# First and last stage of a 16-stage cross-attention: the order of chunks and heads

## The edit

In the stages 0 and 15 the steps take the 13 chunks of heads 0 to 3 of the stage and then the 13 chunks of heads 4 to 7; the other 14 stages are as they were. Of stage 0's preparation, the items that only the second half needs (`max` 32 to 63, `shift` 1, `spread` 2 and 3) move from the prologue into slots 0 to 42 of stage 0, and the preparation of stage 1 moves to slots 24 to 92 there, with its last part as before. In the last stage the first half's copy, `den`, reciprocals, normalisation and its part of `proj` are issued inside the stage, from step 14 on, and the second half's stand behind it. The work as a whole is the same but for one more addition of `proj` results. Selected parts of the diff:

```diff
     CONTEXT_ITEMS = 4
     PREP = [sum(map(len, prep_slots(g))) - 4 for g in range(2)]
+    SPLIT = (0, STAGES - 1)
+    MOVED = 34
+
+    def where(c, j):
+
+        return (j // NC, j % NC) if c in SPLIT else (j % 2, j // 2)
+
+    def adds_with(c, j):
+
+        if c in SPLIT:
+            return j + 1 if j == 0 else j if j <= NC else j - 1
+        return j + 1 if j < 2 else j - 1
 
     def first_use(c):
 
-        n = PREP[0]
+        n = PREP[0] - (MOVED if c == 0 else 0)
         for s in range(c):
             n += (TAIL if s else 0) + (PREP[(s + 1) % 2] if s + 1 < STAGES else 0)
-        return n
+        return n + (2 if c == STAGES else 0)
 
     PER_TURN = first_use(5) - first_use(1)
     assert PER_TURN % BANKS == 0
...
@@ -183,14 +195,50 @@
 
         slots = [[] for _ in range(SLOTS)]
         if tail:
-            slots[3].append(("den", 0))
-            slots[7].append(("den", 1))
+            slots[3].append((c, "den", 0))
+            slots[7].append((c, "den", 1))
             for i in range(8):
-                slots[RECIP[i]].append(("recip", i))
-            slots[PROJ].append(("proj", 0))
-        if prep:
-            slots = [a + b for a, b in zip(slots, prep_slots((c + 1) % 2))]
+                slots[RECIP[i]].append((c, "recip", i))
+            slots[PROJ].append((c, "proj", 0))
+        if c == 0:
+
+            for m in range(32):
+                slots[33 * m // 32].append((-1, "max", 32 + m))
+            slots[35].append((-1, "shift", 1))
+            for i in range(2):
+                slots[40 + 2 * i].append((-1, "spread", 2 + i))
+            late, early = [], []
+            for n, slot in enumerate(prep_slots(1)):
+                for kind, i in slot:
+                    (late if kind in ("shift", "diag", "spread") or n >= MAX_END else early).append((n, kind, i))
+            for n, (_, kind, i) in enumerate(early):
+                at_slot = 24 + 2 * n if n < 4 else 33 + (n - 4) * (MAX_END - 33) // (len(early) - 4)
+                slots[at_slot].append((c, kind, i))
+            for n, kind, i in late:
+                slots[n].append((c, kind, i))
+        elif prep:
+            slots = [a + [(c, *item) for item in b] for a, b in zip(slots, prep_slots((c + 1) % 2))]
+        if c == STAGES - 1:
+
+            slots[60].append((STAGES, "den", 0))
+            for i in range(4):
+                slots[64 + 2 * i].append((STAGES, "recip", i))
+            slots[90].append((STAGES, "proj", 0))
         return numbered(slots, first_use(c))
+
+    def prologue_items():
+
+        items = [("cT", i) for i in range(3)] + [("cxT", 3)] + [("mask", i) for i in range(4)]
+        items += [("q", i) for i in range(2)]
+        vs = [("v", i) for i in range(NC)]
+        items += [vs.pop(0), vs.pop(0)]
+        for m in range(32):
+            items.append(("max", m))
+            if m % 4 == 3:
+                items.append(vs.pop(0))
+        items += [("shift", 0), ("diag", 0), ("diag", 1), ("q", 2), ("spread", 0), ("spread", 1), ("q", 3)]
+        items += vs
+        return numbered([[(-1, *item) for item in items]], 0)[0]
...
+            def normalise_half(i):
+
+                pool.wait_ge(recip_done, 8 * (STAGES - 1) + 4 * (i + 1))
+                pool.wait_ge(pv_free, 2 * (STAGES - 1) + i + 1)
+                cols = slice(i * 2 * S, (i + 1) * 2 * S)
+                nc.gpsimd.tensor_tensor(outT[:, cols], outT[:, cols], rden[:, cols], ALU.mult).then_inc(norm_done, 1)
+
             def body(it, c):
-                for j in range(2, STEPS):
-                    half = den[:, (j % 2) * 4 * S:(j % 2 + 1) * 4 * S]
-                    if j < 4:
-
-                        so_far = probs[:, buffer(c, j - 2), :]
+                for j in range(STEPS):
+                    h, chunk = where(c, j)
+                    if chunk == 0:
+                        continue
+                    half = den[:, h * 4 * S:(h + 1) * 4 * S]
+                    if chunk == 1:
+
+                        so_far = probs[:, buffer(c, j - (1 if c in SPLIT else 2)), :]
                         if c > 0:
...
                         so_far = half
-                        pool.wait_ge(den_added, at(it, 4 * (STEPS - 2), c * (STEPS - 2) + j - 3))
+                        before = adds_with(c, j - (1 if c in SPLIT else 2))
+                        pool.wait_ge(den_added, at(it, 4 * (STEPS - 2), c * (STEPS - 2) + before))
                     pool.wait_ge(probs_done, steps_of(it, c, j + 1))
                     nc.gpsimd.tensor_tensor(half, so_far, probs[:, buffer(c, j), :], ALU.add).then_inc(den_added, 1)
                     if c > 0 and j == NORM_STEP:
                         normalise(it, c)
+                    if c == STAGES - 1 and j == 20:
+                        normalise_half(0)
 
             stages(pool, body)
-            normalise(None, STAGES)
+            normalise_half(1)
...
                 elif kind == "den":
 
-                    pe.wait_ge(den_added, at(it, 4 * (STEPS - 2), c * (STEPS - 2) - 1 + i))
+                    added = NC - 1 if c == STAGES and i == 0 else STEPS - 3 + i
...
                 elif kind == "proj":
-                    pe.wait_ge(norm_done, at(it, 4, c))
+                    pe.wait_ge(norm_done, at(it, 4, c + i))
+                    groups = range(4) if c < STAGES else range(2 * i, 2 * i + 2)
                     for j in range(2):
-                        for g in range(4):
+                        for g in groups:
                             last = nc.tensor.matmul(out[:, j * D:(j + 1) * D],
                                                     outT[:, g * S + j * P:g * S + (j + 1) * P],
-                                                    Wo[:, (c - 1) % 2 * 4 + g, :], start=(g == 0), stop=(g == 3))
+                                                    Wo[:, (c - 1) % 2 * 4 + g, :], start=(g == groups[0]),
+                                                    stop=(g == groups[-1]))
                 last.then_inc(bank_full[bank], 1)
 
...
             def qk(it, c, j, pair):
 
                 if c > 0 or j > 0:
                     pe.wait_ge(shifted, shifts_of(it, c, j - 1, pair + 1))
-                first = (j % 2 * 4 + pair * 2)
+                half, chunk = where(c, j)
+                first = half * 4 + pair * 2
                 split_product(Sc[:, pair, :], cT[c // 2 % 2], Q[c % 2],
-                              slice(j // 2 * P, (j // 2 + 1) * P), slice(first * S, (first + 2) * S))\
+                              slice(chunk * P, (chunk + 1) * P), slice(first * S, (first + 2) * S))\
                     .then_inc(scores_done, 1)
 
...
                 if use is not None:
                     item(None, -1, kind, i, use)
             for j in range(2):
                 for pair in range(2):
                     qk(None, 0, j, pair)
             stages(pe, body)
-            for n, kind in enumerate(("den", "den", "proj")):
-                item(None, STAGES, kind, n % 2, first_use(STAGES) + n)
+            for n, kind in enumerate(("den", "proj")):
+                item(None, STAGES, kind, 1, first_use(STAGES) + n)
 
 
         @block.scalar
...
+            def copy_last_half(i):
+
+                act.wait_ge(pv_done, STEPS * (STAGES - 1) + NC * (i + 1))
+                nc.scalar.activation(outT[:, i * 512:(i + 1) * 512], PV[:, i * 512:(i + 1) * 512], ACT.Copy)\
                   .then_inc(pv_free, 1)
 
...
             stages(dve, body)
             last = first_use(STAGES)
             taken(dve, None, last)
-            taken(dve, None, last + 1)
-            for i in range(8):
+            for i in range(4, 8):
                 part = rden[:, i * P:(i + 1) * P]
                 nc.vector.reciprocal(part, part).then_inc(recip_done, 1)
-            item(None, STAGES, "proj", 0, last + 2)
+            item(None, STAGES, "proj", 1, last + 1)
 
 
 def moe_0(nc, gate_w, w1, b1, w2, b2, ws1, bs1, ws2, bs2, XS, ident):
```

More of the change, by code:

```diff
@@ L174, in numbered @@
             row = []
-            for kind, i in slot:
+            for c, kind, i in slot:
                 takes = kind not in ("recip", "shift", "diag")
-                row.append((kind, i, use if takes else None))
+                row.append((c, kind, i, use if takes else None))
                 use += takes
@@ L289, in flags, with use_of @@
             return c > 0 or it is not None, it is not None or c + 1 < STAGES
-        def use_of(slots, kind, index):
-            return [use for slot in slots for k, i, use in slot if (k, i) == (kind, index)][0]
+        def use_of(slots, c, kind, index):
+            return [use for slot in slots for s, k, i, use in slot if (s, k, i) == (c, kind, index)][0]
         def the_plan(it, c):
             return plan(c, *flags(it, c))
-        def prologue_items():
-            return [item for slot in numbered(prep_slots(0), 0) for item in slot]
         def prep_use(it, c, kind, index):
-            return use_of([prologue_items()] if c < 0 else the_plan(it, c), kind, index)
```

(90 more changed lines are left out.)

## The program it belongs to

```python
def _L0_xattn_ref(x, c, Wq, Wk, Wv, Wo):
    NUM_HEADS = 16
    HEAD_SIZE = 64
    H, D = (NUM_HEADS, HEAD_SIZE)
    B, S = (x.shape[0], x.shape[1])
    N = c.shape[1]
    scale = D ** (-0.5)
    q = (x @ Wq).reshape(B, S, H, D).transpose(0, 2, 1, 3)
    k = (c @ Wk).reshape(B, N, D, H).transpose(0, 3, 2, 1)
    v = (c @ Wv).reshape(B, N, D, H).transpose(0, 3, 1, 2)
    mask = jnp.all(c == 0, axis=-1)[:, None, None, :]
    scores = jnp.einsum('bhsd,bhdn->bhsn', q, k) * scale
    scores = jnp.where(mask, -jnp.inf, scores)
    att = jax.nn.softmax(scores, axis=-1)
    out = jnp.einsum('bhsn,bhnd->bhsd', att, v)
    out = out.transpose(0, 2, 1, 3).reshape(B, S, H * D)
    return out @ Wo
```

## Where the time went without the edit

| what | value |
|---|---|
| median of 3 runs | 2127.22 us (2125.81 to 2131.59) |
| the profiled execution: own time | 2127.05 us |
| its span from the first to the last instruction | 2125.3 us |
| PE, DVE, ACT, POOL busy | 93%, 80%, 50%, 55% of the span |
| first product of scores of stage 0 starts | 79.24 us |
| first copy of the PV sums (end of stage 0) starts | 170.0 us |
| last copy of the PV sums (end of stage 15) starts | 1573.2 us |
| last operation of the first attention starts | 1589.52 us |

### One profiled run, no edit

One profiled execution on the slowest core, in us unless ns is written; L12 is line 12 of the kernel. 1 busy time (PEld: TensorE's weight loads), 2 busy tenths in 40 slices (PEclk: granted clock), 3 DMA queues, 4 the chain that ended last, 5 costly groups with the idle time before them and its releaser, 6 DMA issues. The chain is left out here.

```text
span 2125.3 us, 35171 instructions
## 1 busy us (share of the span) xinstructions
PE 1982.3 (93%) x10757; PEld 1451.8 (68%) x10757; DVE 1693.7 (80%) x4048; ACT 1065.4 (50%) x1493; POOL 1161.7 (55%) x624
## 2 busy tenths in 40 slices
PE   5999999999999999999999999999966899779995
PEld 4677777777677777767777777777645688557774
DVE  7898888888887888888888888888647777757765
ACT  3445445453545545453545545454534799644442
POOL 0275756657575655757575666657764445314340
PEclk9899999999999999999999999999986999879997
DMA  3000000000000000000000000000000212112210
GB/s 95 1 1 17 1 4 17 1 1 4 18 1 4 2 16 1 4 18 1 1 4 17 1 4 1 1 1 1 1 6 16 91 60 75 38 49 63 74 35 24
DMA packets 54855, 40.84 MB, mean 19 GB/s; under 512 B 2500, under 2 KB 51596, under 8 KB 53644
## 3 DMA queue, kind: packets, MB, share of 16 engines
q1 hardware_dynamic: 54668, 38.57, 6.1%
HBM read 37.45 MB, written 1.11 MB: 18 GB/s over the span
## 5 line engine op out<-in xcount | busy, mean ns | idle before, releaser
L374 POOL TENSOR_TENSOR a_den<-a_den,a_probs 128x1024 f32<-128x1024 f32 x352 | 844.3, 2402 | 332.2 <-ACT a_probs L572 331.8
L572 ACT ACTIVATE a_probs<-a_probs,a_mask_col 128x1024 f32<-128x1024 f32 x416 | 478.8, 1151 | 571.8 <-DVE a_probs L741 571.7
L741 DVE TENSOR_TENSOR a_probs<-a_scores,a_shift 128x512 f32<-128x512 f32 x832 | 565.0, 685 | 160.1 <-PE a_scores L399 138.8
L682 DVE CUSTOM_DVE_ANT_0 a_work<-a_work,a_mask_row 128x400 f32<-128x400 f32 (+1 forms) x1024 | 571.7, 589 | 47.7 <-PE a_work L431 47.3
L479 PE MATMUL a_pv<-a_probs,a_V 128*64 128x256 f32 x3328 | 405.2, 385 | 1.0 <-ACT a_probs L572 0.9
L397 PE MATMUL a_scores<-a_Q_hi,a_cT_hi 128*128 128x512 f32 x832 | 345.7, 415 | 6.4 <-DVE a_probs L741 4.6
L431 PE MATMUL a_work<-a_cT_hi,a_Q_hi 128*128 128x400 f32 (+1 forms) x1024 | 328.0, 369 | 2.4
L398 PE MATMUL a_scores<-a_Q_lo,a_cT_hi 128*128 128x512 f32 x832 | 328.1, 394 | 0.0
L399 PE MATMUL a_scores<-a_Q_hi,a_cT_lo 128*128 128x512 f32 x832 | 326.6, 393 | 0.0
L479 PEld LDWEIGHTS a_pv<-a_probs,a_V 128*64 128x64 f32 x3328 | 220.5, 136 | 150.3 <-issue 39.1
L431 PEld LDWEIGHTS a_work<-a_cT_hi,a_Q_hi 128*128 128x128 f32 x1024 | 193.7, 190 | 98.3 <-issue 43.1
(11 more groups left out here) (319 smaller groups left out, 2849.4 us busy)
## 6 DMA issues: line engine op xcount, KB each, us to landing
m_gate_rows<-gate_scratch SPq DMA_DIRECT2D x8, 1024.0 KB, 4.9
a_c_nat<-in_ctx_dram SPq DMA_DIRECT2D x8, 768.0 KB
b_c_in<-in_ctx_dram SPq DMA_DIRECT2D x8, 768.0 KB
b_c_nat<-in_ctx_dram SPq DMA_DIRECT2D x8, 768.0 KB
m_w_raw<-in_L_ffn_W_dram SPq DMA_DIRECT2D x16, 256.0 KB, 5.0
a_acc<-in_x_dram SPq DMA_DIRECT2D x8, 128.0 KB, 2.1
out_dram<-tokens SPq DMA_DIRECT2D x4, 256.0 KB, 2.3
a_V<-in_L_xattn_Wq_dram SPq DMA_DIRECT2D x1, 512.0 KB, 6.6
```

Of the source, the lines that this page charges most:

```text
L374: nc.gpsimd.tensor_tensor(half, so_far, probs[:, buffer(c, j), :], ALU.add).then_inc(den_added, 1)
L572: nc.scalar.activation(probs[:, buffer(c, j), :], probs[:, buffer(c, j), :], ACT.Exp, bias=mask_col[:, c // 2 % 2, j // 2:j // 2 + 1]).the ...
L682: nc.vector.tensor_tensor_reduce(out=X[:, bank, :w], in0=X[:, bank, :w], in1=mask_row[:, off:off + w], scale=1.0, scalar=-3e38, op0=ALU.ad ...
L741: nc.vector.tensor_tensor(probs[:, buffer(c, j), pair * 2 * S:(pair + 1) * 2 * S], Sc[:, pair, :], shift[:, first:first + 2 * S], ALU.add) ...
```

## Timing with the edit

The edit hardly moved the run time (-0.31%).

| | before | changed |
|---|---|---|
| median | 2127.22 us (7 runs, 2125.81 to 2131.59) | 2121.39 us (7 runs, 2120.53 to 2122.96) |
| ratio | | 0.9969, 95% interval 0.9959 to 0.998 |
| span of the profiled execution | 2125.3 us | 2121.2 us |

The kernel became 5.8 us faster by the medians. The two traces cut the first attention at the same five marks: the first product of scores, the first copy of the PV sums behind stage 0, the one behind stage 14, the last copy of all, and the last operation of the first attention.

A forecast was written before the change was run, and what follows sets the result against it. The prediction took the prologue as bound by DVE's reductions and stage 0 as having DVE slack. It gained 9 us at the start and 4 at the end: 2127.2 - 9 - 4 = about 2114 us, 2108 to 2121 in 8 of 10 cases.

The forecast's parts named there:

- the price of stage 0: Stage 0: DVE's 17.7 us free take 17.0 us of reductions plus about 1.5 us; stage 98 to 99 us, 8 us longer.
- its way to the other side: Stage 0: DVE and PE alternate in waiting, over 20 us growth, tail's 6 us given back; about 2131 us, no own chance.
- PE's full row: Stage 0: PE gets 32 more products; its busy share was already full, though that figure counts overlaps.
- The prologue: Before stage 0: bound by DVE's maximum reductions; moving 32 out, 0.53 us each, takes 17.0 us off.
- the order as even: Prologue: two q items no longer ahead of the maxima, the 2.44 us diagonal now behind the last needed; counted as even.
- The end: Behind stage 15: half the serial chain, 6.4 us, moves into stage 15, which is charged 2 us; net 4 us gained.

## Looking back

### Why the prediction was too hopeful

The direction was right and the size was not: 13 us were forecast, and 5.8 us were measured.

**Main cause.** Stage 0 grew by 13.4 us, from 90.8 to 104.2 us, and gave back most of the 15.6 us that the shorter prologue had won: 2.2 us were left at the start, where 9 us had been forecast. Stage 0 was bound by PE before (busy for 90.9 of 91.0 us, without a wait). The order of the heads is free there: with the order changed alone the stage took 90.7 us. Pushing stage 1's preparation into slots 24 to 92, with nothing moved, took it to 95.3 us (+4.6); adding the 32 row maxima moved out of the prologue, their shift and their spreads took it to 104.2 us (+8.9).

**The step that failed** was the price of stage 0. The prediction took DVE's idle time of 17.7 us as room for 17.0 us of reductions, gave PE's share of the new work no term of its own, and put the stage at 98 to 99 us, 8 us longer. DVE did get the work that was forecast (91.4 us busy, 91.8 forecast), but the idle time was not room. 17.1 us of it was DVE waiting for PE's products, and PE waited for nothing. It also lay in the wrong place: in stage 0 of the kernel before DVE was full (9.99 and 9.97 of 10 us) from 139 to 159 us. The room cannot be moved between steps either: steps 2 to 6 with no preparation in their slots still take 2.61 us each, in which DVE works for about half the time and waits up to 2.1 us for PE. So the denser slots won 5.4 us in steps 0 to 8 and lost 10.2 us behind them. In the later steps of the changed kernel both engines are nearly full, DVE more than PE (busy time by stretch; PE's comes first, DVE's third):

```profile
132.00:142.00 10.00, 9.68 (x55) 7.04 (x56) 9.82 (x32) 3.94 (x4) 6.24 (x3) 1.00 0.00 0
142.00:152.00 10.00, 9.88 (x56) 6.66 (x53) 9.97 (x34) 4.07 (x6) 6.34 (x4) 1.00 0.01 2
```

A stage in which PE limits one part and DVE another is longer than either engine's sum, here 104.2 us with PE busy for 101.3 and DVE for 91.4 us. The prediction named this alternation as its way to the other side, at over 20 us of growth; the denser slots alone gave 4.6 us. The Trainium skill's page "Perfetto Trace Analysis" (Identifying the Most-Contended Engine) warns that TensorE's matmul busy share is no good measure of how near it is to its peak, and points to the weight-load share; here that share was 73% (66.8 of 91.0 us), and yet the stage had no room on PE that the change could use. The prediction discounted PE's full row because it counts overlapping matmuls, and here the full row was right: the kernel before shows no wait of PE in it.

**Where the moved maxima are paid.** Each of the two engines alone is enough to hold the steps that contain them. Here are the steps 2 to 6 with nothing moved, in the changed kernel, with the moved products cut to 16 columns, and with the moved reductions cut to 16 columns:

```profile
85.94:96.41 10.47, 10.29 (x60) 6.17 (x58) 5.53 (x8) 4.61 (x5) 9.51 (x5) 1.00 0.00 0
70.45:83.82 13.37, 13.37 (x80) 9.55 (x76) 13.19 (x41) 4.62 (x5) 10.02 (x5) 1.00 0.01 2
68.85:81.85 13.00, 12.49 (x77) 8.69 (x73) 13.00 (x41) 4.61 (x4) 9.97 (x5) 1.00 0.01 2
68.11:80.75 12.64, 12.64 (x74) 9.43 (x72) 8.02 (x43) 4.61 (x4) 9.68 (x5) 1.00 0.01 2
```

In the changed kernel PE and DVE are both full. With thin products DVE is full, with thin reductions PE is, and of the 2.9 us that the moved maxima add to these steps only 0.4 and 0.7 us go away. For the stage as a whole, thin reductions left DVE 10.4 us less to do and the stage lost only 1.4 us. Thin products took 0.5 us off it, but a 16-column product still loads its weights (0.19 us), so that run took only 1.6 us off PE and does not bound PE's part. What the stage would take with both thinned was not measured. By the times between exponentials, of the 8.9 us about 4.6 us fall in steps 0 to 8 and 4.2 us in the steps 8 to 12; from step 12 on nothing changes. The 4.2 us were unchanged by thinning either engine (18.4 and 18.5 us for the steps 8 to 12, 18.6 us as changed), so neither the products' nor the reductions' width alone explains them. 1.5 us of them fall between the exponentials of steps 8 and 9 (5.7 us against 4.2 us), the rest in the steps 9 to 12, where the second half's shift and diagonal now stand in DVE's queue, here in the timeline:

```profile
100.59 0.18 DVE L765 TENSOR_REDUCE a_neg_max<-a_maxes 128x8 f32<-128x32 f32 x1
...
100.80 0.86 DVE L770 TENSOR_SCALAR a_neg_max<-a_neg_max 128x8 f32<-128x8 f32 x1
...
101.44 0.45 PE L491 MATMUL a_work<-a_cT_hi,a_Q_hi 128*128 128x402 f32 x1
...
101.69 1.23 DVE L778 TENSOR_TENSOR a_shift_diag<-ident,a_neg_max 128x1024 fp32r<-128x1024 f32 x1
...
102.00 3.17 POOL L432 TENSOR_TENSOR a_den<-a_den,a_probs 128x1024 f32<-128x1024 f32 x1 [0.37 <-ACT a_probs L638]
```

DVE is held for 2.3 us, in which it frees no bank for PE's next maxima. That this block costs the 2.7 us of the steps 9 to 12 was argued from the timeline and not tested, and the cause of the other 1.5 us is open. Spreading the q and v items out took the steps behind step 8 from 71.7 to 67.9 us but the first ones from 26.2 to 28.3 us, 1.6 us less in all.

**The prologue.** 17 us were forecast and 15.6 us were seen, and the near match is partly luck. From the first reduction to the last it is 18.7 us less (35.3 to 16.6 us), and the first starts 0.7 us earlier. But from the start of the last reduction to the first product of scores it is 3.9 us more (4.9 to 8.8 us), as the diagonal is now built behind the last reduction; the prediction had counted the order as even. The granted clock has a part in it. Kernels with the same prologue differ by up to 2.3 us in when they reach the first scores: 79.2 to 80.1 us in four traces with all 64 maxima in it, 62.1 to 64.4 us in four with 32. Of the latter, the two at 62.1 us had 6.8 us at half the granted clock up to there, the changed kernel at 63.7 us had 10.2 us and the one at 64.4 us had 13.4 us. The means are 16.5 us apart, so the size of this term was right.

**The end.** 6.4 us were to leave the tail and 2 us to be charged to stage 15, net 4. Measured were 6.1 and 2.4 us, net 3.7, and the kernel with only the last stage changed shows the same two numbers. With the denser slots alone 11.1 us instead of 10.2 us stand behind stage 15, with 10.0 instead of 6.8 us of it at half the granted clock. This term was right.

### What to carry to other kernels

Idle time of an engine is room for more work only if nobody makes it wait: look at what ended the idle time before spending it, and if it is another engine without waits of its own, put a price on the new work's share on that other engine too. Do the sum for each stretch and not for the stage: a stage that has slack early and is full late cannot trade one for the other, and emptying slots wins only down to the time of a step with nothing in it (here 2.61 us). Halving a serial tail by finishing half the outputs earlier paid off here: 6.1 us won for 2.4 us paid.

### What the hardware showed that was not expected

- A 16-column product was hardly cheaper than one of 400 columns in PE's busy time, where each product has a weight load of its own: thinning 32 of them took only 1.6 us off. The weight load stays at 0.19 us, and the product itself is drawn with 0.17 us or more (0.34 us or more at 400 columns). A product's end is modelled, so these are not times of the array.
- A DVE operation on 128x8 elements took 0.86 us in the changed kernel's stage 0, against 0.17 us in the prologue, where POOL was idle, and at most 0.40 us anywhere in the kernel before. It ended at 101.66 us, and POOL's addition beside it at 101.63 us. POOL's next addition, beside the 1.23 us operation that followed on DVE, took 3.17 us instead of 2.4 us. The Trainium skill's page "SBUF — State Buffer" (Terms) says that DVE and GpSimd arbitrate for one exclusive pair of ports and that the loser is blocked for the whole instruction; the two long durations agree with that, and no run here isolates it.
- The first stage of the second and third turn of the hardware loop took 96.4 to 98.2 us from one execution to the next, with code that is the same in all kernels, and the granted clock parts the short ones from the long ones. Over the eight traces, the seven of these stages with 3.3 us at half the granted clock took 97.4 to 98.2 us, and the nine at the full clock 96.4 to 97.0 us. PE had been idle for 1.4 to 2.0 us shortly before the clock fell; in two of the nine it was idle for 1.4 and 1.5 us and the clock did not fall. A single trace can thus be 2 us off for reasons outside the change.
